# Splitting the first group's row maxima into two halves and re-pacing the first pass of a causal attention

**Trace summary.** How to read it: one execution, slowest core, us unless ns; L and a number is a source line. 1 busy time by engine, 2 the same in 40 slices (tenths; PEclk the granted TensorE clock), 3 DMA queues, 4 the chain that set the end, 5 groups by cost and what they waited for, 6 DMA issues and landing times. The chain is left out here.

```text
span 939.3 us, 12085 instructions; the slowest of 8 cores (917.1 to 939.3 us)
## 1 busy us (share of the span) xinstructions
PE 766.9 (82%) x4172; PEld 470.2 (50%) x4172; DVE 450.7 (48%) x1158; ACT 386.6 (41%) x841; POOL 100.0 (11%) x120
## 2 busy tenths in 40 slices
PE   5766899989668897789876675799949969999597
PEld 2422343334237776655452234466636646665486
DVE  3758888731335456640664533466631224546122
ACT  2510555673524344212422333576633135566231
POOL 1060000000000000000000003334200032222000
PEclk9965999999779998779999787999988877888577
DMA  7451900000400000010000805000000000000000
GB/s 227 162 123 32 229 2 2 2 2 1 134 2 1 1 2 1 2 45 0 1 2 0 268 0 191 1 1 1 1 1 1 0 0 1 1 1 1 0 1 23
DMA packets 24284, 34.46 MB, mean 37 GB/s; under 512 B 4840, under 2 KB 15720, under 8 KB 24096
## 3 DMA queue, kind: packets, MB, share of 16 engines
q1 hardware_dynamic: 24224, 33.69, 12.6%
HBM read 28.31 MB, written 3.70 MB: 34 GB/s over the span
## 5 line engine op out<-in xcount | busy, mean ns | idle before, releaser
L759 ACT ACTIVATE ca_pt<-ca_p_s 128x512 f32<-128x512 f32 (+3 forms) x192 | 79.2, 496 | 79.7 <-PE ca_p_s L660 65.3
L623 PE MATMUL ca_p<-ca_ks,ca_qs 96*128 96x512 bf16 (+3 forms) x152 | 50.9, 360 | 20.2 <-PEq L96 10.2
L777 DVE CUSTOM_DVE_ANT_0 g_Y<-ca_p,g_mqk 128x256 f32<-128x256 f32 (+3 forms) x98 | 45.3, 490 | 19.4 <-PE ca_p L623 11.2
L657 PE MATMUL ca_p_s<-ca_qs,ca_ks 99*128 99x512 bf16 (+3 forms) x192 | 50.6, 332 | 2.4 <-DMA ca_qs<-ca_mt 2.1
L1564 ACT ACTIVATE lo_pr<-lo_p_s,lo_nm 128x256 f32<-128x256 f32 (+1 forms) x80 | 35.9, 460 | 35.9 <-DVE lo_nm L1632 35.9
L623 PEld LDWEIGHTS ca_p<-ca_ks,ca_qs 96*128 96x128 bf16 x152 | 14.3, 100 | 61.2 <-DVE ca_mp L777 26.3
L669 PE MATMUL ca_p_o<-ca_pt,ca_vg 128*32 128x512 f32 (+3 forms) x384 | 40.9, 498 | 1.2 <-DVE ca_osb L804 0.6
L1632 DVE TENSOR_REDUCE lo_nm<-lo_p_s 128x2 f32<-128x512 f32 (+1 forms) x40 | 24.7, 658 | 34.2 <-PE lo_p_s L1445 34.1
L1399 PE MATMUL lo_p_q<-lo_gx,g_lo_wq 128*128 128x128 f32 x176 | 27.7, 324 | 13.8 <-POOL lo_gx L1375 13.8
L780 DVE TENSOR_REDUCE ca_mp<-ca_p 128x1 f32<-128x512 f32 x54 | 35.2, 681 | 6.2 <-PE ca_p L623 5.8
L2189 DVE SCALAR_TENSOR_TENSOR ml_hh<-ml_p_a,g_ml_vec,ml_ge 128x320 f32<-128x320 f32 (+1 forms) x24 | 12.4, 518 | 52.4 <-ACT ml_ge L2152 52.4
(11 more groups left out here) (349 smaller groups left out, 1681.0 us busy)
## 6 DMA issues: line engine op xcount, KB each, us to landing
g_ml_w<-in_mlp_w_dram SPq DMA_DIRECT2D x2, 1536.0 KB, 14.2
ca_qs<-part_dram SPq DMA_DIRECT2D x18, 128.0 KB, 5.2
ca_ks<-part_dram SPq DMA_DIRECT2D x18, 128.0 KB, 6.1
g_wmod<-in_wmod_dram SPq DMA_DIRECT2D x1, 1536.0 KB, 14.9
part_dram<-sp_part SPq DMA_DIRECT2D x6, 256.0 KB, 2.9
part_dram<-g_part SPq DMA_DIRECT2D x6, 256.0 KB, 2.5
g_tab<-in_tab_dram SPq DMA_DIRECT2D x1, 1536.0 KB, 11.0
g_ml_w<-in_mlp_w_dram SPq DMA_DIRECT2D x2, 768.0 KB, 14.8
```

The costliest lines, as they stand in the source:

```text
L623: pe.matmul(bank[:, 0:c1 - c0], qs[r][0:R0, j, t * P:(t + 1) * P], ks[r][0:R0, j, c0:c1], start=True, stop=True).then_inc(s_s1, 1)
L657: ins = pe.matmul(p_s[j][:, c0:512], ks[u][0:R0 + 3, j, kt * P:(kt + 1) * P], qs[u][0:R0 + 3, j, n * 512 + c0:(n + 1) * 512], start=True, ...
L759: act.activation(pt[:, st % 2, j, c0:512], p_s[j][:, c0:512], ACT.Exp).then_inc(s_ex, 1)
L777: ins = dve.tensor_tensor_reduce(kept[:, n % 2, 0:c1 - c0], bank[:, 0:c1 - c0], mqk[:, 512 - (c1 - c0):512], 1.0, -3.0e38, ALU.add, ALU.ma ...
```

**Timings so far.**

| | us |
| --- | --- |
| median of 2 timed runs | 980.37 (940.58 and 1020.15) |
| the profiled execution's own time | 941.07 |
| its span on the slowest core (core 5) | 939.3 |
| spans of the eight cores | 917.1 to 939.3 |
| PE, DVE, ACT busy, core 5 | 766.9, 450.7, 386.6 |
| first unit of the first pass starts | 52.1 |
| first matmul of the first step starts | 90.4 |
| last matmul of a step's scores starts | 217.3 |

**Reference program.**

```python
y = x @ W.T + b                       # q, k, v: heads of 16
scores = einsum('bhqd,bhkd->bhqk', qc, k) * scale
scores = where(k_pos > q_pos, -inf, scores)
p = softmax(scores, axis=-1)          # needs the maximum of every row of queries
oc = einsum('bhqk,bhkd->bhqd', p, v)
out = oc.transpose(0, 2, 1, 3).reshape(Bx, Tx, Dx) @ Wo.T + bo
```

**Modification.** The maxima now go out in five turns instead of four: round 0 in two halves (queries 0 to 511, made by its first 16 units, and queries 512 to 1023), rounds 1 to 3 whole. A turn is split by VectorE as soon as its last unit is reduced. Before the first step stand 30 units instead of 64. The other 162 units go to the steps by a list: 9, 9, 6, 6, 7, 7, 7, 7, 8 in the first nine steps and 5 in each step behind them, so that the last 20 steps carry none. Round 0's second half is turned in step 2 and waited for at step 4, the first step on queries 512 to 1023. On the DMA queue the loads of round 1 now stand behind the sending of the first half. The interludes of the modulation rows (`mod_row`, `mod_turn`) stand after units 3 and 9 instead of 7 and 27.

```diff
--- before.py
+++ after.py
@@ -527,16 +527,23 @@
     units = [(t, c, j) for t in range(NT) for c in range(t // 4 + 1) for j in range(4)]
     NS, NU = 4 * len(steps), len(units)
     NST = len(steps)
-    PER_STEP = NU // NST
-    SPLIT, TURN = NST - 4, NST - 3
-    AHEAD = NU + PER_STEP * (NST - SPLIT)
+    HALF = 4 * (NT // 2)
+    AHEAD = 30
     EARLY = AHEAD - 4
+    TURN = NST - 3
+    turns = [(0, 0, NT // 2), (0, NT // 2, NT)] + [(r, 0, NT) for r in range(1, NR)]
+    pace = [9, 9, 6, 6, 7, 7, 7, 7, 8] + [5] * (NR * NST)
 
     def ahead(r, st):
 
 
-        first = AHEAD + PER_STEP * (NST * r + st)
-        return [divmod(x, NU) for x in range(first, min(first + PER_STEP, NR * NU))]
+        g = NST * r + st
+        first = AHEAD + sum(pace[:g])
+        return [divmod(x, NU) for x in range(min(first, NR * NU), min(first + pace[g], NR * NU))]
+
+    def used(z):
+
+        return turns[z][0] * NU + (HALF if z == 0 else NU)
 
     with ExitStack() as ctx:
         s = Scope(nc, ctx, "ca")
@@ -573,19 +580,21 @@
         with nc.Block() as block:
             @block.sync
             def _(sp):
-                def maxima(r, u):
-                    sp.wait_ge(s_me, r + 1)
+                def maxima(z):
+                    r, t0, t1 = turns[z]
+                    sp.wait_ge(s_me, z + 1)
                     for j in range(4):
-                        sp.dma_start(qs[u][R0:R0 + 3, j, :], mt[32 * j:32 * j + 3, :]).then_inc(s_md, 16)
-
+                        sp.dma_start(qs[r][R0:R0 + 3, j, t0 * P:t1 * P], mt[32 * j:32 * j + 3, t0 * P:t1 * P]).then_inc(s_md, 16)
+
+                maxima(0)
                 sp.wait_ge(g["s_saved"][1], SAVES)
                 load_group(sp, g, 1, 0, NBLK, s_ld[0])
-                maxima(0, 0)
+                maxima(1)
                 for r in range(2, NR):
                     load_group(sp, g, r, 0, NBLK, s_ld[r - 1])
                 fetch(sp, s_ahead, g["causal_ahead"])
-                for r in range(1, NR):
-                    maxima(r, r)
+                for z in range(2, len(turns)):
+                    maxima(z)
                 fetched(sp, s_ahead, g["causal_ahead"])
 
             @block.gpsimd
@@ -641,10 +650,11 @@
                         ins = pe.transpose(p_o[:, q * 32:(q + 1) * 32], mrow[0:32, 1, q * P:(q + 1) * P], g["ident"][0:32, 0:32])
                     ins.then_inc(s_mrt, 1)
 
-                def turn_maxima(r):
+                def turn_maxima(z):
+                    r, t0, t1 = turns[z]
                     pe.wait_ge(s_on, 2 * max(0, r - 1) + (r > 0))
-                    pe.wait_ge(s_dv, upto(r, 6, 6))
-                    for t in range(NT):
+                    pe.wait_ge(s_dv, upto(z, 6, 6))
+                    for t in range(t0, t1):
                         ins = pe.transpose(p_m[:, :].bitcast(BF16)[:, t * P:(t + 1) * P],
                                            n3[:, t, :, :].rearrange("p j e -> p (j e)"), idb[:, :])
                     ins.then_inc(s_mt, 1)
@@ -685,38 +695,44 @@
 
                 for x in range(AHEAD):
                     first_pass(*divmod(x, NU))
-                    if x == 7:
+                    if x == 3:
                         pe.wait_ge(g["s_late"], 16 * (len(g["late_loads"]) + 1))
                         for b in range(5):
                             mod_row(b, (p_m, p_o)[b // 4])
-                    if x == 27:
+                    if x == 9:
                         mod_turn()
-                    if x == NU - 1:
+                    if x == HALF + 5:
                         pe.wait_ge(s_mc, 3)
                         turn_maxima(0)
                 for half in s_mx:
                     pe.wait_ge(half, EARLY // 2)
                 for r in range(NR):
-                    pe.wait_ge(s_md, 64 * (r + 1))
                     pe.wait_ge(s_ones, r + 1)
                     for st in range(NST):
                         fresh = ahead(r, st)
+                        if st == 0:
+                            pe.wait_ge(s_md, 64 * (r + 1 + (r > 0)))
+                        if (r, st) == (0, 4):
+                            pe.wait_ge(s_md, 64 * 2)
+                        third = (len(fresh) + 2) // 3
                         for q, n in fresh[0:1]:
                             first_pass(q, n)
                         for j in range(2):
                             scores(r, r, st, j)
-                        for q, n in fresh[1:2]:
+                        for q, n in fresh[1:third]:
                             first_pass(q, n)
                         for j in range(2, 4):
                             scores(r, r, st, j)
-                        for q, n in fresh[2:3]:
+                        for q, n in fresh[third:2 * third]:
                             first_pass(q, n)
                         if NST * r + st:
                             before = divmod(NST * r + st - 1, NST)
                             for j in range(4):
                                 values(before[0], before[0], before[1], j)
-                        for q, n in fresh[3:]:
+                        for q, n in fresh[2 * third:]:
                             first_pass(q, n)
+                        if (r, st) == (0, 2):
+                            turn_maxima(1)
                         if st == 1 and r:
                             denominators(r - 1, 1)
                         if st == 3 and r:
@@ -726,7 +742,7 @@
                         if st == 7:
                             spread(r, 0)
                         if st == TURN and r + 1 < NR:
-                            turn_maxima(r + 1)
+                            turn_maxima(r + 2)
                 for j in range(4):
                     values(NR - 1, NR - 1, NST - 1, j)
                 denominators(NR - 1, 1)
@@ -779,24 +795,30 @@
                     else:
                         ins = dve.tensor_reduce(mp[:, t, c, j:j + 1], bank[:, 0:c1 - c0], AX_X, ALU.max)
                     ins.then_inc(s_mx[n % 2], 1)
-
-                def split_maxima(r):
-                    link = Chain(dve, s_dv, r, 6)
+                    for z in range(len(turns)):
+                        if r * NU + n + 1 == used(z):
+                            split_maxima(z)
+
+                def split_maxima(z):
+                    r, t0, t1 = turns[z]
+                    ts = slice(t0, t1)
+                    link = Chain(dve, s_dv, z, 6)
                     for half in s_mx:
-                        dve.wait_ge(half, upto(r, NU // 2, NU // 2))
-                    dve.wait_ge(s_mt, r)
-                    link(dve.tensor_tensor(nm[:, :, :], mp[:, :, 0, :], mp[:, :, 1, :], ALU.max))
-                    link(dve.tensor_scalar(n3[:, :, :, 0], nm[:, :, :], -1.0, None, ALU.mult))
-                    link(dve.scalar_tensor_tensor(m_r[:, :, :], nm[:, :, :], -1.0, n3[:, :, :, 0], ALU.mult, ALU.subtract))
-                    link(dve.tensor_copy(n3[:, :, :, 1], m_r[:, :, :]))
-                    link(dve.tensor_tensor(m_r[:, :, :], m_r[:, :, :], n3[:, :, :, 1], ALU.subtract))
-                    link(dve.tensor_copy(n3[:, :, :, 2], m_r[:, :, :]))
+                        dve.wait_ge(half, used(z) // 2)
+                    dve.wait_ge(s_mt, z)
+                    link(dve.tensor_tensor(nm[:, ts, :], mp[:, ts, 0, :], mp[:, ts, 1, :], ALU.max))
+                    link(dve.tensor_scalar(n3[:, ts, :, 0], nm[:, ts, :], -1.0, None, ALU.mult))
+                    link(dve.scalar_tensor_tensor(m_r[:, ts, :], nm[:, ts, :], -1.0, n3[:, ts, :, 0], ALU.mult, ALU.subtract))
+                    link(dve.tensor_copy(n3[:, ts, :, 1], m_r[:, ts, :]))
+                    link(dve.tensor_tensor(m_r[:, ts, :], m_r[:, ts, :], n3[:, ts, :, 1], ALU.subtract))
+                    link(dve.tensor_copy(n3[:, ts, :, 2], m_r[:, ts, :]))
                     link.close()
 
-                def copy_turned(r):
-                    dve.wait_ge(s_mt, r + 1)
-                    dve.wait_ge(s_md, 64 * r)
-                    dve.tensor_copy(mt[:, :], p_m[:, :].bitcast(BF16)).then_inc(s_me, 1)
+                def copy_turned(z):
+                    r, t0, t1 = turns[z]
+                    dve.wait_ge(s_mt, z + 1)
+                    dve.wait_ge(s_md, 64 * z)
+                    dve.tensor_copy(mt[:, t0 * P:t1 * P], p_m[:, :].bitcast(BF16)[:, t0 * P:t1 * P]).then_inc(s_me, 1)
 
                 def copy_sums(r, n):
                     dve.wait_ge(s_pv, upto(r, NS, 16 if n == 0 else NS))
@@ -825,22 +847,19 @@
 
                 for x in range(AHEAD):
                     maximum(*divmod(x, NU))
-                    if x == 43:
+                    if x == HALF - 3:
                         dve.wait_ge(s_mrt, 1)
                         turned = p_m[:, :].rearrange("p (q j z) -> p j q z", q=4, j=4)
                         for part, own in ((M0[:, 4:12], turned[:, 0:2, :, 0]), (M1[:, 0:8], turned[:, 2:4, :, 0])):
```

(9 more changed lines are left out.)

**Outcome.** The edit cost 0.88% of the run time.

| | before | after |
| --- | --- | --- |
| median of the timed runs, us | 940.58 (11 runs) | 953.68 (12 runs) |
| fastest run, us | 939.89 | 947.24 |
| the profiled execution's own time, us | 941.07 | 945.72 |
| its span on the slowest core, us | 939.3 (core 5) | 943.6 (core 0) |

The changed kernel is slower: the ratio to the kernel before is 1.0088, 95% interval 1.0059 to 1.0118.

The account below looks back on a forecast made before the run. The prediction took VectorE and TensorE as both nearly full in the steps with units, with two banks between them. Its terms, 18 - 14 - 1, gave 3 us saved of 941, so 938 us, range 928 to 948.

Parts of the forecast that it names:

- a late second half: Round 0's second half of maxima, turned in step 2 and wanted at step 4: 1 us lost.
- The early start: Ahead of the first step: 34 units fewer at about 0.5 us each, first exponentials 18 us earlier.
- The price of the units beside the steps: In the 28 steps carrying 162 units: VectorE needs 3.4 us a step, TensorE 3.3, taken as 3.5.
- The given-back term: In the attention steps: 28 at 3.5 us plus 20 at 2.1, 140 us against 126, 14 us given back.
- The price of 0.2 us a unit: TensorE's cost of a unit beside a step, from 2.9 us with four units and 2.1 without.
- The split itself: Sending round 0's maxima in two halves: no term of its own, only 1 us for the late second half.
- the strongest way to the other side: First steps at the 0.55 clock, second half late, bunched units blocking TensorE: 3.8 us a step, 949 us in all.

**Why the prediction was wrong.**

The prediction gave 938 us, 3 us saved, from three terms: 18 us saved ahead of the first step, 14 us given back in the steps, 1 us for a late second half. The kernel became slower, 1.0088 of the time before, and the attention ended 18.3 us later.

**The early start was right in kind, a little smaller.** 34 units were taken from the front at about 0.5 us each, and the first exponential was to come 18 us earlier. It came 15.6 us earlier, at 76.4 instead of 92.0 us (mean of eight cores).

**The price of the units beside the steps is the step that failed.** The prediction took both engines as nearly full: VectorE's work came to 3.4 us a step, TensorE's to 3.3 at 0.2 us a unit, and "With both nearly full and two banks between them I take 3.5". VectorE's work was forecast well, 93.6 us in the first 28 steps, 3.34 each. TensorE's was not: its matmuls were busy for 102.1 us of these steps, 3.65 each, which alone is more than 3.5. And TensorE, the fuller engine, was idle for another 16.2 us. So the steps took 118.3 us (mean of the cores), 4.2 each. In the same 28 steps of the kernel before TensorE had been busy for 76.3 of 82.6 us, 92%; it fell to 86%. It stands idle when both banks hold units that VectorE has not yet reduced, and VectorE stands idle (75 and 83% busy in the two parts of these steps on core 5, 77 and 81% before) while TensorE is at scores or values. The given-back term was 33.9 us, 162.6 against 128.7 from first to last exponential, not 14.

**The main cause, then:** units put beside steps in which TensorE was already 92% busy make these steps longer by far more than they save ahead of the first one. A unit taken from the front saved 15.6 / 34 = 0.46 us, and a unit put beside the steps cost 33.9 / 34 = 1.0 us. TensorE was busy for 23.4 of the 33.9 us and idle for the other 10.4. The price of 0.2 us a unit, read from steps with four units and steps with none, did not hold for the fifth to ninth. Where both kernels ran at full clock, in the tenth to 28th step, the fifth unit cost TensorE 0.31 us (56.4 against 50.6 us busy, 19 units more) and the step 0.55 us (65.2 against 54.7 us). Four runs bear on this.

- With the maxima beside the steps cut to half of their columns the exponentials lasted 147.0 us instead of 162.6. Part of that is the clock; at like clocks some 40% of the work taken from VectorE came back as time.
- With the scores matmuls of the first nine steps run twice these took 52.7 us instead of 51.8, but at a mean granted clock of 0.84 instead of 0.72. At one clock (0.77 and 0.76) they took 55.8 us instead of 50.6, for 5.7 us more of TensorE's busy time. So TensorE's work is nearly all on the path there, and VectorE's only in part.
- With the units dealt in quite another way inside the steps the exponentials lasted 163.6 us, so the dealing is not the cause.
- With four units a step instead of five behind the ninth the tenth to 28th step took 3.16 us each instead of 3.50, and the exponentials lasted 159.4 us.

**The split itself was put at nothing, and it cost 10 us.** With the maxima of round 0 sent in two halves, but all 64 units still ahead of the first step and four in each of 32 steps, the first exponential came 5.1 us later than before, the exponentials lasted 133.7 us instead of 128.7, and the last came 10.0 us later. That is 10.0 of the 18.3 us. Against that run the moved units brought the start forward by 20.6 us and cost 28.9 us beside the steps, 0.61 saved and 0.85 paid for each, 8.3 us lost in all. So against the prediction the price of the moved units is off by 15 us (28.9 for 14) and the missing term by 10. The two kernels were profiled on different chips. The kernel took 935.9 us in one execution, where the kernel before took 923.7. Of the later start 1.45 us is a wait for the loads of the next round, which now stand behind the first half on the queue; where the rest, and the 3.01 instead of 2.88 us for a step of four units, come from stays open. In the full change the first unit of the next round is wanted only in the third step and showed no such wait.

**The clock was named as the strongest way to the other side, and it holds part of it.** The sentence said that the first steps might run at the 0.55 clock, the second half arrive late and the bunched units block TensorE, for a step of 3.8 us and 949 us in all. Each was seen in part. The 949 us came out (1.0088 of 941), but by luck: a step took 4.2 us, not 3.8, and the later stages, which the diff does not touch, were 11.8 us shorter. In the first nine steps the mean core was granted 0.72 of full speed, against 0.90 before. With four units a step behind the ninth, which leaves these nine steps as they are, one core was granted 0.90 there and took 46.7 us, where the changed kernel took 51.8 and the kernel before 27.9. So at the clock of before some 19 of the 24 us remain. Over the whole attention the cores of the changed kernel differ mainly in the clock. Their stretches from first to last exponential, one line each for core 7 and core 1:

```profile
77.40:236.00 158.60, 137.68 (x939) 54.90 (x937) 105.54 (x338) 80.08 (x192) 4.31 (x7) 0.92 0.26 49
```

```profile
76.60:242.50 165.90, 145.58 (x935) 57.34 (x937) 106.01 (x338) 80.10 (x191) 4.31 (x7) 0.86 0.23 47
```

At a granted clock of 0.92 the stretch takes 158.6 us, at 0.86 165.9 us, with VectorE's work alike. The time at the lower of the two levels (1.2 GHz, where 2.4 GHz is full) is about 25 us in the first and 46 in the second, twice the missing share of the stretch: 0.36 us lost for each. Before, such time was 8.4 us on the mean core, after 36.5, so by these two cores some 10 of the 33.9 us go with the clock. That is an estimate from a comparison of cores, not shown by a run that moves the clock alone. TensorE's matmuls were busy 91% of the first nine steps before and 85% after (core 5), so the lower clock looks like a second price of the same crowding, which no run shows by itself. By the Trainium skill, "TensorE: Matmul & The Clock Gate", Part 1, the clock is set by how busy TensorE has been of late; with each scores matmul of the nine steps run twice the mean clock of these steps on core 0 went from 0.71 to 0.87, which agrees.

**The second half came late by little.** It was put at 1 us. TensorE waited 1.2 to 1.8 us for that DMA in the changed kernel, 1.5 on the mean core.

**Why the whole lost less than the attention.** The attention ended 18.3 us later and the mean span grew by 6.4. On the chips of the experiments the kernel before took 923.7 and 924.0 us, and three variants of the change (four units a step behind the ninth, the scores run twice, the units dealt otherwise), whose last exponentials came at 236, 240 and 241 us, 16 to 20 later than in the profile of the kernel before, took 943, 945 and 949 us, 20 to 25 more. There the loss arrives at the end whole: with four units a step behind the ninth the ratio is 1.0224. On the chip of the timed pair the kernel before lost time in its last layer to a lower clock, which the last section shows.

**What to carry to other kernels.**

Read the price of one more piece of work from steps as full as the ones you will make, not from the slope between empty and half full ones. Where two engines hand each other work through two buffers and one of them has other work in its fixed order, take the busy share that the fuller of them reaches today as the ceiling (here TensorE's 92%, which fell to 86% when the steps grew fuller), not 97%. Before work is moved from an idle stretch into a full one in order to start earlier, price both ends, here 0.46 us saved for each 1.0 us paid, and give the reordering itself a term, here 10 us. And where a run adds work to TensorE, compare cores at one granted clock: in one run here the clock rose with the work and hid nearly all of its price.

**What the runs showed of the hardware.**

**Column groups ran together only back to back.** Four heads' value matmuls on four column groups of TensorE, eight instructions of 512 columns in float32, took 1.06 us. Where single units stood between the heads, a head with another matmul before and behind it took 1.04 us alone, and the exponentials of that run lasted 195.8 us instead of 162.6. The Trainium skill, "TensorE: Matmul & The Clock Gate", Part 3, states that matmuls on different tiles of the array run concurrently, which the 1.06 us bear out.

**A third level of the granted clock, in some cores, late in the program.** On the chip of the timed pair six of the eight cores of the kernel before ran a long stretch of the last layer at 0.81. The same stretch of core 5 and of core 2 of the kernel before:

```profile
800.00:870.00 70.00, 67.26 (x394) 44.23 (x394) 37.46 (x70) 41.96 (x93) 17.88 (x16) 0.81 0.00 1
```

```profile
800.00:870.00 70.00, 61.71 (x441) 41.74 (x440) 41.16 (x72) 41.76 (x94) 18.01 (x16) 1.00 0.00 1
```

The part of the span behind the last exponential took 710.7 to 721.5 us on the six cores with that level and 698.1 and 699.6 us on the two without. In the profile of the changed kernel no core had it, and that part took 692.6 to 703.6 us. This goes with the 11.8 us by which the rest was shorter on the mean core, and it would explain why the ratio is 1.0088 and not near 1.02. The Trainium skill, "TensorE: Matmul & The Clock Gate", Part 1, tells of a current limiter that takes a whole die to 13/16 once three of its cores run dense matmuls. It was hardly a matter of the one execution that was profiled: ten of the eleven timed ones of the kernel before took 939.9 to 943.8 us on that chip, as the profiled one did (941.07), and about 924 us on the two others. Whether the change itself moved the cores out of the level no run here settles.
